# Attention on 64-row halves of the PE array: two heads side by side, a score summed from two products, the maxima from four of six terms

## The chip, the cores and the metric

The kernel runs on one NeuronCore of a Trainium2 chip. Five engines work from queues of their own: TensorE (PE; its weight loads are listed as PEld), VectorE (DVE), ScalarE (ACT), GpSimd (POOL) and SyncE (SP, which only issues DMAs here). They wait for each other through semaphores. The metric is the device time of one execution in microseconds.

## The reference, cut to what matters

The program is a bidirectional Mamba-2 block, then self-attention with a residual, a gate and a routed mixture of experts. The change touches the attention alone. Per batch (2 of them), with 2048 tokens and 16 heads of 16 dimensions each:

```
q, k, v = src @ q_w, src @ k_w, src @ v_w          # float32
q = q * (a learned scale per head) / sqrt(16)
s = q @ k.T                                          # 2048 x 2048 for each head
p = exp(s - max(s)) ; attn = (p @ v) / sum(p)        # softmax
```

A score needs nearly float32 accuracy, while the kernel multiplies in bf16. So q and k are each split into bf16 parts (high, low, lower), and a score is the sum of six products of parts over 16 dimensions: 96 rows of contraction. Three more rows carry the negated row maximum of the query, split in three, against rows of ones, so that the sum comes out as score minus maximum and ACT only has to take exp.

## The kernel before, in words

Heads are taken in 8 groups of 4 (`GROUPS`, two batches by four groups). A group has 4 blocks of 512 queries; a group and a block make a unit, 32 of them (`UNITS`). A unit has 16 steps (`KT`), each over 128 keys, so there are 512 steps. `attention_order` writes out the order of all work as one list, and each engine walks it and does its share; this list alone sets each engine's order. At step t of the list:

- `score` (L1296), in two halves of two heads: for each head one matmul, 99 rows of contraction, 128 keys x 512 queries, into one PSUM bank. Two heads fill one of the two tiles `score_psum` (two banks each). ACT takes the exp of 128x1024 at once (L1350) into `p_exp`. The score of the next step may write the tile when that exp is done (`exped`).
- `max` (L1307), four to a step and 20 steps ahead (`LEAD`): a matmul of 96 rows, 128 queries x 512 keys, for a later unit, whose result DVE reduces to a maximum for each query (L1378). These results go through three single banks, `round_psum`, used in turn, so that a `max` matmul waits until DVE has reduced the one three before it (`bank_read`).
- `weigh` (L1327): p times v for the step before, four heads in four 32-column strips of the array, float32, which PE runs as two passes (8 records).
- rarely, in the same rotation of banks: `turn_rows` (L1315, the maxima turned into rows and sent to `q_stack` by four small DMAs of SP), `turn_out` (L1336, the result of a unit turned back, which DVE divides at L1393 and L1396), `project` (L882) and `scale` (L890), which make q and k of the next group.

The list of one step reads: score half 0, max 0, score half 1, max 1, weigh, max 2, max 3, and then what is due at that step. The first 20 rounds have maxima alone; the last 20 steps have no maxima.

The stacks `q_stack` and `k_stack` hold the parts of four heads, 16 rows for each of the six terms. SP fills them from DRAM (`stack_on_sync`, L963), 12 DMAs for a group, double buffered. `Stacks` builds them; the rows of ones are filled once (L1049).

Of the kernel before, what the change touches and what calls it, by code (L numbers as in the profile page):

```python
# [12 lines left out]
P = 128  # L13
# [4 lines left out]
BLK = 512  # L18
# [794 lines left out]
ROWS = TERMS * HD  # L813
MROWS = 3
HG = 4
# [9 lines left out]
class Stacks:  # L825
# [3 lines left out]
    def __init__(self, nc, sems, scope, srcT):  # L829
        def sb(name, shape, dt=F32):  # L830
# [3 lines left out]
        self.qs = sb("q_stack", [ROWS + MROWS, 2, HG, SEQ], BF16)  # L834
        self.ks = sb("k_stack", [ROWS + MROWS, 2, HG, SEQ], BF16)
# [12 lines left out]
        self.ones_in = sems.dma("ones_fill", [0])  # L848
# [12 lines left out]
                      for s in range(SB)]  # L861
        self.stacked = [sems.dma(f"stack{slot}", [(n, t, kind) for n in range(slot, len(GROUPS), 2)
                                                         for t in range(TERMS) for kind in "qk"]) for slot in range(2)]
# [77 lines left out]
def split_on_sync(nc, sp_, S, n, j):  # L941
    w = HG * HD
    for s, _, p, q in S.blocks(j):
        sp_.wait_ge(*S.rest2.at(n, s))
        if n >= 2:
            sp_.wait_ge(*S.stacked[n % 2].at(n - 2, TERMS - 1, "k"))
        k = slice(w - q.start, 2 * w - q.start)
        for kind, row, of in (("q", 0, q), ("k", w, k)):
            nc.sync.dma_start(S.qk_dram[n % 2, row:row + w, :, s * BLK:(s + 1) * BLK],
                              p[of, :, :]).then_inc(*S.saved[s].up(n, kind))  # L950


def stack_on_sync(nc, sp_, S, n, t, scored):
# [7 lines left out]
    for kind, dst, base, part in (("q", S.qs, 0, Q_TERMS[t]), ("k", S.ks, HG * HD, K_TERMS[t])):  # L961
        rows = S.qk_dram[slot, base:base + HG * HD, part, :].rearrange("(h r) c -> r h c", h=HG)
        nc.sync.dma_start(dst[t * HD:(t + 1) * HD, slot, :, :], rows).then_inc(*S.stacked[slot].up(n, t, kind))  # L963


def residual_and_values(nc, sems, ctx, K, io, mixed, srcT, S, V, src_mv, src_rstd, x1_dram, x1_saved):
# [18 lines left out]
    flat = S.ks[ROWS:, :, :, :].rearrange("p a h c -> p (a h c)")  # L985
# [40 lines left out]
    with nc.Block() as block:  # L1026
# [18 lines left out]
        def _(act):  # L1045
# [3 lines left out]
            nc.scalar.dma_start(heads(flat, flat.shape[1] // P, P),  # L1049
                                over_mid(S.ones, flat.shape[1] // P)).then_inc(*S.ones_in.up(0))  # L1050
# [110 lines left out]
LEAD = KT + 4  # L1161
SPLIT_STEPS = 25


def attention_order():
# [22 lines left out]
    for t in range(-LEAD, total + 4):  # L1188
# [16 lines left out]
def attention(nc, sems, ctx, K, S, V, attn):  # L1205
# [36 lines left out]
    max_row = [sems.dma(f"max_row{i}", [(u, h) for u in range(i, NU, 2) for h in range(HG)]) for i in range(2)]  # L1242
    scored = sems.events("scored", pairs)
# [22 lines left out]
    with nc.Block() as block:  # L1266
        @block.sync
        def _(sp_):
            for what, u, j, i in order:
                if what == "turn_rows":  # L1270
                    n, q = UNITS[u]
                    sp_.wait_ge(*rows_stored.at(u))
                    for h in range(HG):
                        nc.sync.dma_start(qs[ROWS:ROWS + MROWS, n % 2, h, q * BLK:(q + 1) * BLK],
# [7 lines left out]
        def _(pe):  # L1282
            pe.wait_ge(*zero.at(0))
            for step in order:
                what, u, k, i = step
                if what == "score":
                    n, q = UNITS[u]
                    if k == 0 and i == 0:
                        pe.wait_ge(*max_row[u % 2].at(u, HG - 1))
                        if u == 0:  # L1290
                            pe.wait_ge(*S.ones_in.at(0))
                    if (u, k) != (0, 0):
                        pe.wait_ge(*exped.at(*back(u, k, 1), i))
                    for two in range(2):
                        h = i * 2 + two
                        m = nc.tensor.matmul(ebank[i][:, two, :], ks[:, n % 2, h, k * P:(k + 1) * P],  # L1296
                                             qs[:, n % 2, h, q * BLK:(q + 1) * BLK], start=True, stop=True)
                    m.then_inc(*scored.up(u, k, i))
                if what == "max":
                    n, q = UNITS[u]  # L1300
                    h, c = k // CPB, k % CPB
                    at = q * BLK + c * P
                    if q == 0 and k == 0 and i == 0:
                        pe.wait_ge(*S.stacked[n % 2].at(n, TERMS - 1, "k"))
# [64 lines left out]
        def _(ve):  # L1369
            nc.vector.memset(pv[:, :], 0.0).then_inc(*zero.up(0))  # L1370
            for step in order:
                what, u, k, i = step
                if what == "max":
                    h, c = k // CPB, k % CPB
# [3 lines left out]
                    nc.vector.tensor_reduce(mx[:, c * HG + h, i:i + 1], bank[step][:, :], AX_X,  # L1378
# [776 lines left out]
```

## Time and profile before

| | |
|---|---|
| three runs | 2915.46 / 2919.11 / 2919.78 us, median 2919.11 |
| profiled execution | 2916.24 us, its span 2914.4 us |
| mean granted TensorE clock in it | 0.937 |
| PE, DVE, ACT busy | 88%, 74%, 59% of the span |
| attention, scores and maxima together | 910.3 to 2387.3 us of the span (492 steps) |
| attention, last 20 steps without maxima | 2387.3 to 2431.2 us |

The profile is of one execution. In rows of the timeline, a start in us stands first, then the length in us, the engine, the line and operation, the tiles, and how many instructions the row merges (x2, x4). A matmul's length includes the time until its result has left the array, so that two in a row overlap: a row "x2" of 0.60 us with single ones of 0.38 us means that the second began 0.22 us after the first.

### The profile page before, as it was taken

What the parts mean: (1) busy time and instruction counts of PE and PEld (TensorE: products, weight loads), DVE (VectorE), ACT (ScalarE), POOL (GpSimd) and SP (SyncE); (2) the same over time, 40 slices, a digit from 0 to 9 for tenths busy, and PEclk for the clock granted to TensorE, in tenths of its full rate; (3) what the DMA queues carried; (4) which work ended last, traced back from release to release, by engine and by line L of the source; (5) the groups of instructions that cost most, each with busy time, mean ns of one, the idle gap of its engine ahead of it and who ended that gap; (6) DMA issues with size and microseconds to landing.
All of it is one profiled execution on the core that took longest, in us unless ns stands there. A gap on an engine that the chain in (4) does not pass through costs nothing. (4 is left out here: it accounts for less than half of the span.)

```text
span 2914.4 us, 39620 instructions
## 1 busy us (share of the span) xinstructions
PE 2555.6 (88%) x14092; PEld 1117.4 (38%) x14092; DVE 2153.8 (74%) x4254; ACT 1726.9 (59%) x2204; POOL 908.8 (31%) x1040
## 2 busy tenths in 40 slices
PE   6599999998549999999999999999999998829930
PEld 6266666665412333323333333333232323615520
DVE  4477777786728888888888888888888862916638
ACT  2477877775213667676776676766766775203314
POOL 1277777787511111110011101101000001265556
PEclk9799999999767999999999999999999999869975
DMA  3422222221440221303040040220400001049951
GB/s 94 137 85 75 91 87 84 84 87 48 133 65 12 34 33 24 44 18 38 12 55 1 12 55 12 33 24 12 55 2 1 1 1 49 22 180 359 356 196 59
DMA packets 119384, 201.79 MB, mean 69 GB/s; under 512 B 12244, under 2 KB 90964, under 8 KB 114068
## 3 DMA queue, kind: packets, MB, share of 16 engines
q1 hardware_dynamic: 104688, 131.66, 19.3%
q0 software_dynamic: 11808, 64.81, 6.0%
q10 hardware_dynamic: 2691, 2.79, 0.3%
q8 instruction: 112, 1.84, 0.3%
q14 instruction: 85, 0.69, 0.1%
HBM read 163.08 MB, written 35.65 MB: 68 GB/s over the span
## 5 line engine op out<-in xcount | busy, mean ns | idle before, releaser
L1378 DVE TENSOR_REDUCE max_part<-round_psum 128x1 f32<-128x512 f32 x2048 | 1281.5, 684 | 245.3 <-PE round_psum L1307 241.5
L1350 ACT ACTIVATE p_exp<-score_psum 128x1024 f32<-128x1024 f32 x1024 | 992.8, 1022 | 360.3 <-PE score_psum L1296 360.1
L1307 PE MATMUL round_psum<-k_stack,q_stack 96*128 96x512 bf16 x2048 | 714.4, 389 | 43.6 <-DMA k_stack<-qk_rows 39.6
L1296 PE MATMUL score_psum<-q_stack,k_stack 99*128 99x512 bf16 x2048 | 611.1, 380 | 1.6 <-DMA q_stack<-max_rows 0.8
L1327 PE MATMUL pv_psum<-p_exp,values 128*17 128x512 f32 x4096 | 539.5, 598 | 0.0
L1307 PEld LDWEIGHTS round_psum<-k_stack,q_stack 96*128 96x128 bf16 x2048 | 158.5, 97 | 623.4 <-DVE max_part L1378 385.3
L563 PE MATMUL rot<-tokens_t,w_in 128*128 128x512 f32 x576 | 274.4, 605 | 32.1 <-DVE bc_conv L701 28.9
L1296 PEld LDWEIGHTS score_psum<-q_stack,k_stack 99*128 99x128 bf16 x2048 | 195.0, 98 | 259.4 <-issue 23.9
L1411 POOL CAST max_parts<-max_neg 128x16 bf16<-128x16 f32 x96 | 20.4, 213 | 702.5 <-DVE max_neg L1384 671.2
L770 POOL TENSOR_TENSOR decay<-cum_rows_in,scan_cum 128x1024 f32<-128x1024 f32 x64 | 121.4, 1898 | 125.2 <-DMA cum_rows_in<-cum_rows 62.5
L923 POOL TENSOR_SCALAR q_scale<-q_scale 128x512 f32<-128x512 f32 x16 | 9.9, 620 | 470.3 <-ACT q_scale L905 470.3
L693 DVE SCALAR_TENSOR_TENSOR rot<-conv_in,chan,rot 128x512 f32<-128x512 f32 x160 | 120.5, 753 | 43.6 <-ACT rot L626 40.3
L563 PEld LDWEIGHTS rot<-tokens_t,w_in 128*128 128x128 f32 x576 | 104.7, 193 | 125.0 <-issue 87.9
L1327 PEld LDWEIGHTS pv_psum<-p_exp,values 128*17 128x17 f32 x4096 | 68.0, 95 | 217.4 <-issue 215.2
L612 PE MATMUL rows_psum<-w_out,y_gated 128*128 128x256 f32 x512 | 126.3, 389 | 0.0
L1861 ACT ACTIVATE expert_g<-e_g,expert_w 128x128 f32<-128x128 f32 x156 | 58.7, 456 | 97.1 <-PE e_g L1833 97.1
L660 ACT ACTIVATE decay<-decay 128x1024 f32<-128x1024 f32 x64 | 67.5, 1055 | 74.1 <-POOL decay L770 73.6
L1825 PE MATMUL e_h<-expert_w,expert_xt 128*128 128x512 f32 x156 | 78.7, 628 | 24.8 <-ACT expert_xt L1853 18.3
L612 PEld LDWEIGHTS rows_psum<-w_out,y_gated 128*128 128x128 f32 x512 | 92.4, 190 | 9.9
L1875 DVE TENSOR_TENSOR expert_h<-e_h,expert_b 128x512 f32<-128x512 f32 x39 | 27.0, 692 | 87.8 <-PE e_h L1825 87.8
L715 DVE TENSOR_TENSOR x_dt<-xt_psum,scan_dt 128x512 f32<-128x512 f32 x64 | 43.9, 687 | 59.5 <-PE xt_psum L576 59.5
L900 ACT COPY qk_raw<-round_psum 128x512 f32<-128x512 f32 x28 | 16.4, 586 | 114.8 <-PE round_psum L882 114.8
(241 smaller groups left out, 3356.0 us busy)
## 6 DMA issues: line engine op xcount, KB each, us to landing
cum_rows_in<-cum_rows SPq DMA_DIRECT2D x64, 512.0 KB, 3.8
cum_pairs_in<-cum_rows SPq DMA_DIRECT2D x120, 128.0 KB, 3.6
qk_rows<-qk_parts SPq DMA_DIRECT2D x64, 192.0 KB, 3.1
q_stack<-qk_rows SPq DMA_DIRECT2D x48, 256.0 KB, 14.4
k_stack<-qk_rows SPq DMA_DIRECT2D x48, 256.0 KB, 16.1
expert_rows<-zeros SPq DMA_DIRECT2D x2, 2496.0 KB, 17.6
expert_x<-expert_rows SPq DMA_DIRECT2D x39, 128.0 KB, 7.9
expert_results<-expert_out SPq DMA_DIRECT2D x39, 128.0 KB, 5.2
```

The costliest lines, as they stand in the source:

```text
L563: m = nc.tensor.matmul(bank[n, c][:, :], w_in[:, k, col:col + P], xnT[:, k, span(block_at(n) * BLK, BLK, d)], start=(k == 0), stop=(k == K ...
L612: m = nc.tensor.matmul(rows_bank[:, 0:D], yg[:, two, c, :], w_out[d][:, c, :], start=False, stop=(c == CI - 1), skip_group_check=True)
L660: nc.scalar.activation(M[:, two, :], M[:, two, :], ACT.Abs).then_inc(*act_own.up())
L693: nc.vector.scalar_tensor_tensor(t[:, :], pre[:, c, i:i + BLK], tap(d, c, i), t[:, :], ALU.mult, ALU.add).then_inc(*own.up())
L770: nc.gpsimd.tensor_tensor(heads(M[:, two, :], NH, P), heads(cum[:, q % 2, :], NH, P), over_last(scan_of("cum", d, q), P), ALU.subtract).th ...
L1296: m = nc.tensor.matmul(ebank[i][:, two, :], ks[:, n % 2, h, k * P:(k + 1) * P], qs[:, n % 2, h, q * BLK:(q + 1) * BLK], start=True, stop=True)
L1307: nc.tensor.matmul(bank[step][:, :], qs[0:ROWS, n % 2, h, at:at + P], ks[0:ROWS, n % 2, h, i * BLK:(i + 1) * BLK], start=True, stop=True). ...
L1327: m = nc.tensor.matmul(pv[h * 32:h * 32 + VW, :], V[:, b * KT + k, g * HG + h, :], pt[:, (k * 2 + h // 2) % 4, h % 2, :], start=(k == 0), ...
L1350: nc.scalar.activation(pt[:, (k * 2 + i) % 4, :, :], ebank[i][:, :, :], ACT.Exp).then_inc(*exped.up(u, k, i))
L1378: nc.vector.tensor_reduce(mx[:, c * HG + h, i:i + 1], bank[step][:, :], AX_X, ALU.max).then_inc(*maxed.up(u, k, i))
L1825: m = nc.tensor.matmul(hp[two][:, :], xT[:, two, k, :], W[:, s, k * FF:(k + 1) * FF], start=(k == 0), stop=(k == KD - 1))
L1861: e = nc.scalar.activation(gT[:, two, c, :], gp[two][:, c * P:(c + 1) * P], ACT.Gelu, scale=W[:, s, o + c:o + c + 1], bias=W[:, s, o + FT ...
```

## The change

Contraction is now over 64-row halves of the array. Four of the six terms of a head (64 rows, "main") lie in one half, the other two terms and the three rows of the maximum (35 rows, "rest") in the other half. Even heads have main in rows 0 to 63, odd heads in rows 64 to 127, and rest in the opposite half. So a main of an even and a main of an odd head use different halves of the array, and so do two rests.

- A score is two matmuls, `main` (start) and later `score` (the rest, which adds to the same bank). A tile of two heads takes two mains and two rests, 8 matmuls to a step where there were 4. `score` waits for its `main` by a new event.
- A `max` matmul uses the 64 main rows alone. `max_at` numbers the maxima so that those of an even and an odd head alternate.
- The order of a step is now: main 0, max 0, max 1, score 0, main 1, max 2, max 3, score 1, weigh, and what is due. In the last 20 steps it is main 0, main 1, score 0, score 1, weigh.
- The stacks are filled with 24 DMAs of half the size for a group, the rows of ones with 8 DMAs where there was one.

```diff
@@ the rows @@
-ROWS = TERMS * HD
 MROWS = 3
+MAIN = 4 * HD
+REST = (TERMS - 4) * HD
+MAIN_AT = [slice(0, MAIN), slice(MAIN, 2 * MAIN)]
+REST_AT = [slice(MAIN, MAIN + REST + MROWS), slice(0, REST + MROWS)]
+MROWS_AT = [slice(at.stop - MROWS, at.stop) for at in REST_AT]
+def term_rows(t, odd):
+    first = MAIN_AT[odd].start + t * HD if t < 4 else REST_AT[odd].start + (t - 4) * HD
+    return slice(first, first + HD)
+def max_at(k, i):
+    p, rest = divmod(k, 2 * CPB)
+    return 2 * p + i % 2, rest // 2, 2 * (rest % 2) + i // 2
@@ stack_on_sync @@
-        rows = S.qk_dram[slot, base:base + HG * HD, part, :].rearrange("(h r) c -> r h c", h=HG)
-        nc.sync.dma_start(dst[t * HD:(t + 1) * HD, slot, :, :], rows).then_inc(*S.stacked[slot].up(n, t, kind))
+        rows = S.qk_dram[slot, base:base + HG * HD, part, :].rearrange("(h two r) c -> two r h c", two=2, r=HD)
+        for odd in range(2):
+            nc.sync.dma_start(dst[term_rows(t, odd), slot, odd::2, :],
+                              rows[odd]).then_inc(*S.stacked[slot].up(n, t, kind, odd))
@@ residual_and_values, on ACT's queue @@
-            nc.scalar.dma_start(heads(flat, flat.shape[1] // P, P),
-                                over_mid(S.ones, flat.shape[1] // P)).then_inc(*S.ones_in.up(0))
+            for slot in range(2):
+                for h in range(HG):
+                    nc.scalar.dma_start(heads(S.ks[MROWS_AT[h % 2], slot, h, :], SEQ // P, P),
+                                        over_mid(S.ones, SEQ // P)).then_inc(*S.ones_in.up(slot, h))
@@ attention_order @@
         for half in range(2):
             if scoring:
+                yield "main", u, k, half
+            if ahead:
+                yield "max", mu, mk, 2 * half
+                yield "max", mu, mk, 2 * half + 1
+            if scoring and ahead:
                 yield "score", u, k, half
-            if ahead:
-                yield "max", mu, mk, half
+        if scoring and not ahead:
+            yield "score", u, k, 0
+            yield "score", u, k, 1
         if weighing:
             yield "weigh", *divmod(t - 1, KT), 0
-        if ahead:
-            yield "max", mu, mk, 2
-            yield "max", mu, mk, 3
@@ attention, on PE @@
+                if what == "main":
+                    n, q = UNITS[u]
+                    if (u, k) != (0, 0):
+                        pe.wait_ge(*exped.at(*back(u, k, 1), i))
+                    for odd in range(2):
+                        h, rows = i * 2 + odd, MAIN_AT[odd]
+                        m = nc.tensor.matmul(ebank[i][:, odd, :], ks[rows, n % 2, h, k * P:(k + 1) * P],
+                                             qs[rows, n % 2, h, q * BLK:(q + 1) * BLK], start=True, stop=False)
+                    m.then_inc(*main_in.up(u, k, i))
                 if what == "score":
...
-                    if (u, k) != (0, 0):
-                        pe.wait_ge(*exped.at(*back(u, k, 1), i))
-                    for two in range(2):
-                        h = i * 2 + two
-                        m = nc.tensor.matmul(ebank[i][:, two, :], ks[:, n % 2, h, k * P:(k + 1) * P],
-                                             qs[:, n % 2, h, q * BLK:(q + 1) * BLK], start=True, stop=True)
+                    pe.wait_ge(*main_in.at(u, k, i))
+                    for odd in range(2):
+                        h, rows = i * 2 + odd, REST_AT[odd]
+                        m = nc.tensor.matmul(ebank[i][:, odd, :], ks[rows, n % 2, h, k * P:(k + 1) * P],
+                                             qs[rows, n % 2, h, q * BLK:(q + 1) * BLK], start=False, stop=True)
                     m.then_inc(*scored.up(u, k, i))
                 if what == "max":
...
-                    h, c = k // CPB, k % CPB
+                    h, c, keys = max_at(k, i)
...
-                    nc.tensor.matmul(bank[step][:, :], qs[0:ROWS, n % 2, h, at:at + P],
-                                     ks[0:ROWS, n % 2, h, i * BLK:(i + 1) * BLK], start=True,
+                    rows = MAIN_AT[h % 2]
+                    nc.tensor.matmul(bank[step][:, :], qs[rows, n % 2, h, at:at + P],
+                                     ks[rows, n % 2, h, keys * BLK:(keys + 1) * BLK], start=True,
                                      stop=True).then_inc(*summed.up(u, k, i))
```

What this does to PE's order, first inside a step in the steady stretch. The names are the tiles with their bank numbers: `round_psum` is written by a max (L1307 before, L1347 now), `score_psum` by a score (L1296 before; now L1323 for main and L1335 for the rest), `pv_psum` by weigh. Before:

```order
L1307 MATMUL round_psum2<-k_stack,q_stack 128x512
L1307 MATMUL round_psum0<-k_stack,q_stack 128x512
L1296 MATMUL score_psum0<-q_stack,k_stack 128x512 x2
L1307 MATMUL round_psum1<-k_stack,q_stack 128x512
L1296 MATMUL score_psum1<-q_stack,k_stack 128x512 x2
L1307 MATMUL round_psum2<-k_stack,q_stack 128x512
L1327 MATMUL pv_psum<-p_exp,values 17x512 x4
L1307 MATMUL round_psum0<-k_stack,q_stack 128x512
```

And the same place now, from one main to the next step's:

```order
L1323 MATMUL score_psum0<-q_stack,k_stack 128x512 x2
L1347 MATMUL round_psum2<-k_stack,q_stack 128x512
L1347 MATMUL round_psum0<-k_stack,q_stack 128x512
L1335 MATMUL score_psum0<-q_stack,k_stack 128x512 x2
L1323 MATMUL score_psum1<-q_stack,k_stack 128x512 x2
L1347 MATMUL round_psum1<-k_stack,q_stack 128x512
L1347 MATMUL round_psum2<-k_stack,q_stack 128x512
L1335 MATMUL score_psum1<-q_stack,k_stack 128x512 x2
L1367 MATMUL pv_psum<-p_exp,values 17x512 x4
L1323 MATMUL score_psum0<-q_stack,k_stack 128x512 x2
```

Before, two maxima stood behind weigh and two were spread in front of it; now all four stand in front of weigh, and the first and the fourth of a step use the same bank (2 here).

SP's queue where the first group's stacks are filled, before (the last of 12 rows and what follows):

```order
L963 DMA q_stack<-qk_rows 16x4x2048
L963 DMA k_stack<-qk_rows 16x4x2048
L1026 UNCONDITIONAL_BRANCH
L1267 UNCONDITIONAL_BRANCH
L1274 DMA q_stack<-max_rows 3x512 x4
```

And now:

```order
L979 DMA q_stack<-qk_rows 16x2x2048 x2
L979 DMA k_stack<-qk_rows 16x2x2048 x2
L1042 UNCONDITIONAL_BRANCH
L1298 UNCONDITIONAL_BRANCH
L1305 DMA q_stack<-max_rows 3x512 x4
```

Each DMA has become two of half the heads; nothing else moved in this queue.

## Rows read from the trace of the kernel before

**Rows 1.** The page: busy time by engine, and the maxima's reduction.

```profile
PE 2555.6 (88%) x14092; PEld 1117.4 (38%) x14092; DVE 2153.8 (74%) x4254; ACT 1726.9 (59%) x2204; POOL 908.8 (31%) x1040
...
L1378 DVE TENSOR_REDUCE max_part<-round_psum 128x1 f32<-128x512 f32 x2048 | 1281.5, 684 | 245.3 <-PE round_psum L1307 241.5
```

**Rows 2.** Windows: busy time in stretches, granted clock, DMA share, GB/s.

```profile
854.00:910.00 56.00, 51.69 (x96) 11.12 (x94) 47.67 (x80) 3.48 (x6) 6.42 (x10) 0.59 0.00 1
...
910.30:2387.30 1477.00, 1477.00 (x8263) 447.69 (x8264) 1260.80 (x2150) 1031.37 (x1137) 134.70 (x243) 1.00 0.16 24
2387.30:2431.20 43.90, 42.65 (x254) 8.29 (x252) 1.75 (x8) 39.55 (x43) 1.08 (x5) 1.00 0.00 1
```

**Rows 3.** Timeline of one plain step, from 1803.17 to 1805.99.

```profile
1803.17 0.11 PEld L1307 LDWEIGHTS round_psum<-k_stack,q_stack 96*128 96x128 bf16 x2 [0.85 <-DVE max_part L1378]
1803.17 0.60 PE L1307 MATMUL round_psum<-k_stack,q_stack 96*128 96x512 bf16 x2
...
1803.60 2.48 DVE L1378 TENSOR_REDUCE max_part<-round_psum 128x1 f32<-128x512 f32 x4 [0.34 <-PE round_psum L1307]
1803.61 0.60 PE L1296 MATMUL score_psum<-q_stack,k_stack 99*128 99x512 bf16 x2
...
1804.25 1.94 ACT L1350 ACTIVATE p_exp<-score_psum 128x1024 f32<-128x1024 f32 x2 [0.89 <-PE score_psum L1296]
...
1804.70 0.38 PE L1307 MATMUL round_psum<-k_stack,q_stack 96*128 96x512 bf16 x1
1805.01 0.13 PEld L1327 LDWEIGHTS pv_psum<-p_exp,values 128*17 128x17 f32 x8 [0.43 <-issue]
...
1805.99 0.10 PEld L1307 LDWEIGHTS round_psum<-k_stack,q_stack 96*128 96x128 bf16 x1 [0.85 <-DVE max_part L1378]
```

**Rows 4.** Timeline of the first rounds, maxima alone.

```profile
859.85 4.26 DVE L1378 TENSOR_REDUCE max_part<-round_psum 128x1 f32<-128x512 f32 x7
...
860.58 0.10 PEld L1307 LDWEIGHTS round_psum<-k_stack,q_stack 96*128 96x128 bf16 x1 [0.49 <-DVE max_part L1378]
```

**Rows 5.** Timeline of a step with turn_out.

```profile
1408.20 0.60 PE L1336 MATMUL round_psum<-const_f,pv_out 128*128 128x128 f32 x4
...
1408.64 0.60 PE L1296 MATMUL score_psum<-q_stack,k_stack 99*128 99x512 bf16 x2
...
1409.39 0.25 DVE L1393 RECIPROCAL rden<-round_psum 128x16 f32<-128x16 f32 x1
...
1410.21 1.28 DVE L1378 TENSOR_REDUCE max_part<-round_psum 128x1 f32<-128x512 f32 x2
```

**Rows 6.** Timeline of the Mamba part: a 64-row matmul and the next on 128 rows.

```profile
426.03 0.22 PE L573 MATMUL gb_psum<-const_f,b_t 64*128 64x64 f32 x1
...
426.18 0.42 PEld L576 LDWEIGHTS xt_psum<-const_f,x_conv 128*128 128x128 f32 x4
```

**Rows 7.** Timeline of the last steps, no maxima.

```profile
2403.15 3.89 ACT L1350 ACTIVATE p_exp<-score_psum 128x1024 f32<-128x1024 f32 x4 [0.86 <-PE score_psum L1296]
...
2407.09 0.12 PEld L1296 LDWEIGHTS score_psum<-q_stack,k_stack 99*128 99x128 bf16 x2 [0.32 <-ACT p_exp L1350]
2407.31 3.89 ACT L1350 ACTIVATE p_exp<-score_psum 128x1024 f32<-128x1024 f32 x4 [0.27 <-PE score_psum L1296]
```

**Rows 8.** The first group's stacks: last issue, DMA share, PE's wait.

```profile
829.13 0.43 SPq L963 DMA_DIRECT2D k_stack<-qk_rows  x1
...
824.00:854.00 30.00, 0.17 (x1) 0.14 (x2) 0.48 (x1) 0.00 (x0) 0.00 (x0) 0.50 0.93 105
...
853.84 2.58 PE L1307 MATMUL round_psum<-k_stack,q_stack 96*128 96x512 bf16 x5 [39.56 <-DMA k_stack<-qk_rows]
```

**Rows 9.** Timeline, PE: two tiles of 64x64, and the full array.

```profile
1428.40 1.88 PE L882 MATMUL round_psum<-tokens_t,w_qk 128*128 128x512 f32 x4
...
2034.72 1.08 PE L890 MATMUL round_psum<-qk_raw,w_sc 64*64 64x512 f32 x4
```

**Rows 10.** Timeline of the first scores, at the lower clock.

```profile
911.10 0.63 PE L1307 MATMUL round_psum<-k_stack,q_stack 96*128 96x512 bf16 x1
...
911.52 1.06 PE L1296 MATMUL score_psum<-q_stack,k_stack 99*128 99x512 bf16 x2
...
911.77 0.69 DVE L1378 TENSOR_REDUCE max_part<-round_psum 128x1 f32<-128x512 f32 x1 [0.85 <-PE round_psum L1307]
```

More of the change, by code:

```diff
@@ L833, in __init__ @@
         self.srcT = srcT
-        self.qs = sb("q_stack", [ROWS + MROWS, 2, HG, SEQ], BF16)
-        self.ks = sb("k_stack", [ROWS + MROWS, 2, HG, SEQ], BF16)
+        self.qs = sb("q_stack", [P, 2, HG, SEQ], BF16)
+        self.ks = sb("k_stack", [P, 2, HG, SEQ], BF16)
         self.w_qk = sb("w_qk", [P, KD, NG, 3 * HG * HD])
@@ L847, in __init__ @@
         self.one = sems.events("ones_row_ready", [0])
-        self.ones_in = sems.dma("ones_fill", [0])
+        self.ones_in = sems.dma("ones_fill", [(slot, h) for slot in range(2) for h in range(HG)])
         self.projected = sems.events("qk_projected", blocks)
@@ L861, in __init__ @@
                       for s in range(SB)]
-        self.stacked = [sems.dma(f"stack{slot}", [(n, t, kind) for n in range(slot, len(GROUPS), 2)
-                                                         for t in range(TERMS) for kind in "qk"]) for slot in range(2)]
+        self.stacked = [sems.dma(f"stack{slot}", [(n, t, kind, odd) for n in range(slot, len(GROUPS), 2)
+                                                         for t in range(TERMS) for kind in "qk" for odd in range(2)]) for slot in range(2)]
     def blocks(self, j):
@@ L945, in split_on_sync @@
         if n >= 2:
[L946 removed]
+            sp_.wait_ge(*S.stacked[n % 2].at(n - 2, TERMS - 1, "k", 1))
         k = slice(w - q.start, 2 * w - q.start)
@@ L1242, in attention @@
     max_row = [sems.dma(f"max_row{i}", [(u, h) for u in range(i, NU, 2) for h in range(HG)]) for i in range(2)]
+    main_in = sems.events("main_scored", [step[1:] for step in order if step[0] == "main"])
     scored = sems.events("scored", pairs)
@@ L1290, in _ @@
                         if u == 0:
-                            pe.wait_ge(*S.ones_in.at(0))
-                    if (u, k) != (0, 0):
-                        pe.wait_ge(*exped.at(*back(u, k, 1), i))
-                    for two in range(2):
-                        h = i * 2 + two
-                        m = nc.tensor.matmul(ebank[i][:, two, :], ks[:, n % 2, h, k * P:(k + 1) * P],
-                                             qs[:, n % 2, h, q * BLK:(q + 1) * BLK], start=True, stop=True)
+                            pe.wait_ge(*S.ones_in.all())
+                    pe.wait_ge(*main_in.at(u, k, i))
[3 more added lines that the diff above has]
+                                             qs[rows, n % 2, h, q * BLK:(q + 1) * BLK], start=False, stop=True)
                     m.then_inc(*scored.up(u, k, i))
@@ L1373, in _ @@
                 if what == "max":
-                    h, c = k // CPB, k % CPB
+                    h, c, keys = max_at(k, i)
                     ve.wait_ge(*summed.at(u, k, i))
@@ L1377, in _ @@
                         ve.wait_ge(*negated.at(u - 1))
-                    nc.vector.tensor_reduce(mx[:, c * HG + h, i:i + 1], bank[step][:, :], AX_X,
+                    nc.vector.tensor_reduce(mx[:, c * HG + h, keys:keys + 1], bank[step][:, :], AX_X,
                                             ALU.max).then_inc(*maxed.up(u, k, i))
```

5 lines of the change are left out of this document (2 added, 3 removed).

## The prediction, made before the changed kernel ran

> **What bounds the kernel now.** I read the page first [rows 1]: PE is busy 88% of the span, DVE 74%, ACT 59%. The windows place this in time [rows 2]: from 910.3 to 2387.3 us, half of the span, PE is busy without a gap at a granted clock of 1.00, while DVE works 1260.8 and ACT 1031.4 of 1477.0 us. These are 492 steps of scores with maxima; the change touches little outside them. The timeline of one step shows the order behind these sums [rows 3]. A step is 2.82 us, from one weight load of the third max (1803.17) to the next (1805.99). PE's eight bf16 matmuls of scores and maxima follow each other every 0.22 us (the row x2 of 0.60 us against single ones of 0.38), 1.74 us in all. The float32 weigh takes the rest: 0.31 us from the start of the last max (1804.70) to weigh's load (1805.01), of which 0.22 is that matmul's own slot and 0.09 is lost, and 0.98 us from there to the next bf16 load. DVE does four reductions in 2.48 us and waits 0.34 for PE; ACT does two exps in 1.94 us and waits 0.89. So PE sets the pace, and nothing else is within 0.3 us of it.
>
> **The sum of work after the change.** If two matmuls on different halves run at the same time, the twelve bf16 matmuls of a step are six pairs: 6 x 0.22 = 1.30 us, and with weigh 1.30 + 0.09 + 0.98 = 2.37 us. DVE's 2.48 us would be the bound, 0.34 us below today, or 167 us over 492 steps. This is the tempting sum. It leaves out the order, so I follow the waits.
>
> **The loop through the three banks.** A max matmul waits until DVE has reduced the max three before it. All four of a step now stand in front of weigh, and the fourth uses the first one's bank (the order of banks 2, 0, 1, 2 in the changed step). So from max 0 of one step to max 0 of the next there is a chain without slack:
> - max 0 starts; DVE begins its reduction 0.43 us later (1803.17 to 1803.60 [rows 3]).
> - That reduction takes 0.69 us (0.68 on average [rows 1]) and PE's load follows 0.05 us behind it. In [rows 4] seven reductions take 4.26 us, so they start every 0.60 us; the first ends at 860.53, and the load comes at 860.58. Max 3 thus starts 1.18 us after max 0.
> - PE goes in order: the rests of half 1 stand behind max 3, 0.22 us; then 0.31 us to weigh's load, 0.99 us to main 0 of the next step, and, as its load can't be fetched early, 0.23 us to max 0.
> Sum: 1.18 + 0.22 + 0.31 + 0.99 + 0.23 = 2.92 us, against 2.825 now. In it PE stands idle some 0.5 us between max 2 and max 3 (main 1 and max 2 are through 0.65 us after max 0, max 3 may start at 1.18), and DVE then waits 0.43 us a step (4 reductions are over 2.49 us after the first begins), more than its 0.34 today. Before, weigh stood between two maxima and two maxima, and the spread hid DVE's answer. The PE time saved is spent waiting, and 0.10 us more. Price: 0.095 x 492 = +47 us. Two other chains have slack: exp of half 1 must end before main 1; the rests of half 1 start 1.40 us after max 0, exp follows 0.42 later and lasts 1.02, so it is done at 2.84, and main 1 comes at 3.37. The new wait of a rest for its main (0.38 us long plus 0.05) is met when two pairs, 0.44 us, have passed; it costs some 0.02 where PE has slack anyhow.
>
> **turn_out.** Thirty times in these steps four transposes come behind weigh, 0.44 us [rows 5]. DVE then spends 0.82 us (1409.39 to 1410.21) on the division. Before, its slack and the two maxima in hand took this up. Now the transposes stand behind weigh, DVE's answer comes late, and the first reduction of the next step starts 0.29 us later than PE's max would let it: last transpose 0.33 + 0.06 behind weigh's end, 0.32 to DVE, 0.82 of work, against 0.65 + 0.23 + 0.43 for max 0's result. Such a step costs 0.87 us over a plain one instead of 0.44: 0.43 x 30 = +13 us.
>
> **Array modes.** From the 64-column transpose of L573 at 426.03 (64 float32 columns, about 0.06 us of streaming) to the load at 426.18 some 0.09 us is lost, as before weigh in [rows 3]; both are places where the used rows or columns of the array change between a half or a strip and the whole [rows 3, 6]. In a plain step there are two such places before (into weigh, out of it) and two after. But turn_rows, turn_out, project and scale used to sit among 128-row matmuls and now sit between weigh and a 64-row matmul: one more place each. With a load that can't be fetched early I take 0.15 us for each, 69 of them beside turn_out: +10 us; bounds 0 and 0.3 us each, 0 to 21 us.
> The Trainium skill (TensorEngine Tiling (Array Packing), section Key Properties) says that changing the tiling mode, not just the tile, drains TensorE. The trace agrees where it can: 0.09 us at each. By that rule the change to 64-row tiling would not be free of cost at these places; without it the 10 us fall away.
>
> **The last 20 steps.** Here ACT and PE alternate: four exps in 4.16 us (2403.15 to 2407.31 [rows 7]), 2.08 us a step. Now main 1 waits for exp 1, and both rests stand behind main 1. Chain: exp's end to the load 0.05 (2407.04 to 2407.09 [rows 7]), main 1 0.23, rests to exp 0.43, two exps 1.94: 2.65 us. That is 0.57 x 19 = +11 us.
>
> **The loads of the stacks.** Only the first group's are waited for: PE stands until 853.84, 24 us after the last issue at 829.13, with the DMA engines 93% busy at 105 GB/s [rows 8]. 24 issues of 0.47 us instead of 12 take 11 us, still inside the transfer. The bytes are the same. Nothing in the trace shows writes that alternate between two sets of partitions; bounds are 12 us less (as fast as SP can issue) and 6 us more (all added issues in front). I take 0, by the DMA share. The eight fills of ones instead of one (1.4 us of ACT's queue then) lie in a stretch where ACT idles; 0. The first rounds of maxima stay at DVE's 0.60 us each [rows 4].
>
> **Do halves pair at all?** The trace has no two matmuls on different row halves over the same 128 columns. The nearest is L890: two 64x64 tiles, four records in 1.08 us, where four full ones take 1.88 us [rows 9]; so two go at once there. Serial is the other end: 0.22 us more for each of six pairs. I take pairing, by the nearest row.
> The Trainium skill (TensorE: Matmul & The Clock Gate, section Measured speedup vs the span model) gives 3.07 times for four row tiles, not 4. No row here shows it. As an estimate from that page, a pair that took 1.30 times a single matmul would add 0.13 us to the loop (two pairs stand in it), 64 us in all.
>
> **The forecast.** 47 + 13 + 10 + 11 = +81 us on the profiled 2916.2 us: 2997 us; the median of the runs is 3 us above that execution, so 3000 us. Its own range, with 0.04 us a step of error in the loop (20 us), the modes (11) and the stacks (12), is 2965 to 3045 us. I give it 0.67.
>
> **Rivals.**
> - *Faster: DVE becomes the bound and the loop does not bite.* For: both sums of work are below 2.5 us, and DVE waits for PE today. Then a step is 2.48 to 2.6 us, -170 to -110 us, and with the other terms (34 us) 2780 to 2840 us. Against: it needs the chain from max 0 to max 0 to be 0.4 us shorter than its measured links. The point from which the sign turns is a plain step of 2.75 us. 0.10, and 0.03 for ending within 0.2% of before, which is about what a measurement of this kernel can tell from no change.
> - *Pairs overlap only in part.* With 0.32 us a pair, the loop is 1.28 + 0.22 + 0.32 + 0.09 + 0.98 + 0.32 = 3.21 us: +190 us, with the rest 3140 us. 0.09.
> - *The halves do not run together.* Twelve bf16 slots of 0.22 and weigh: 2.61 + 1.07 = 3.68 us, +421 us, and with the other terms about 3380 us. The change would then not do what it says. Against it stands [rows 9]. 0.06.
> - *The clock falls.* In the first rounds, where PE does one max in 0.60 us, the granted clock is 0.59 on average, and 1.00 in the steps and even in the last 20 [rows 2]. PE will now pause 0.5 us in each step. At the lower of the two levels, 1.2 GHz, slots are 0.43 us and max to reduction 0.67 (911.10 to 911.52, to 911.77 [rows 10]); with float32 slots doubled as well the loop is 0.67 + 0.74 + 0.43 + 0.52 + 1.84 + 0.43 = 4.6 us. A tenth of the steps at that level is +84 us (3080), all of them +840 us. 0.05.
>
> **Numbers.** Slower by over 0.2% holds the forecast and the last three: 0.67 + 0.09 + 0.06 + 0.05 = 0.87; same 0.03; faster 0.10. The range that should hold 8 in 10 reaches from 2940 (a loop a little shorter than its links say) to 3130 (part of the partly overlapping case and of a clock that falls now and then).
>
> **What would show it.** Right: a plain step of 2.92 us; the load of the fourth max 0.05 us behind the end of the first one's reduction; four reductions of 2.48 us with 0.43 us of DVE idle before the first; mains, maxima and rests starting a few ns apart in twos; PE's busy share below 90% in the steady stretch; 2.65 us a step at the end. Wrong: reductions back to back with no wait for PE (the first rival), bf16 matmuls 0.22 us apart within a pair (the third), or lengths of 0.63 us for them (the last).

## The result, and the profile after

The changed kernel takes 2972.99 us (median of 4 runs, 2972.41 to 2976.52) against 2917.74 (2915.46 to 2919.78): ratio 1.0192, interval 1.0174 to 1.021. It is slower by 55 us, about 2%: the interval lies clear of 1, with 1.02 inside it. Forecast were 3000 us, with a range of 2940 to 3130. The profiled execution is 2972.57 us, its span 2970.7.

The page of the kernel after, its busy times and the four groups that answer to those of before:

```profile
PE 2555.8 (86%) x16140; PEld 992.7 (33%) x16140; DVE 2144.3 (72%) x4254; ACT 1784.9 (60%) x2204; POOL 908.8 (31%) x1040
...
L1418 DVE TENSOR_REDUCE max_part<-round_psum 128x1 f32<-128x512 f32 x2048 | 1270.0, 683 | 278.3 <-PE round_psum L1347 278.1
...
L1347 PE MATMUL round_psum<-k_stack,q_stack 64*128 64x512 bf16 x2048 | 606.8, 387 | 92.3 <-DMA k_stack<-qk_rows 34.8
...
L1335 PE MATMUL score_psum<-q_stack,k_stack 35*128 35x512 bf16 x2048 | 499.7, 385 | 0.0
L1323 PE MATMUL score_psum<-q_stack,k_stack 64*128 64x512 bf16 x2048 | 397.4, 383 | 8.8 <-ACT p_exp L1390 8.8
```

PE's busy time in the whole span did not move against [rows 1], 2555.6 to 2555.8 us, though the twelve bf16 matmuls of a step could now go in six slots of 0.22 us instead of eight. That is a warning about this column: a matmul counts as busy until its result is out (0.38 us, for a slot of 0.22), and of a pause behind it only the rest is seen. The timeline of one plain step, from main 0 (L1323) to the next step's, shows where the slots went; columns as in [rows 3]:

```profile
1801.26 0.13 PEld L1367 LDWEIGHTS pv_psum<-p_exp,values 128*17 128x17 f32 x8 [0.43 <-ACT p_exp L1390]
...
1802.25 0.39 PE L1323 MATMUL score_psum<-q_stack,k_stack 64*128 64x512 bf16 x2
...
1802.48 0.38 PE L1347 MATMUL round_psum<-k_stack,q_stack 64*128 64x512 bf16 x2
...
1802.70 0.39 PE L1335 MATMUL score_psum<-q_stack,k_stack 35*128 35x512 bf16 x2
...
1802.89 2.48 DVE L1418 TENSOR_REDUCE max_part<-round_psum 128x1 f32<-128x512 f32 x4 [0.42 <-PE round_psum L1347]
1802.93 0.38 PE L1323 MATMUL score_psum<-q_stack,k_stack 64*128 64x512 bf16 x2
...
1803.15 0.87 PE L1347 MATMUL round_psum<-k_stack,q_stack 64*128 64x512 bf16 x2
1803.63 0.09 PEld L1347 LDWEIGHTS round_psum<-k_stack,q_stack 64*128 64x128 bf16 x1 [0.60 <-DVE max_part L1418]
...
1803.64 0.60 PE L1335 MATMUL score_psum<-q_stack,k_stack 35*128 35x512 bf16 x2
1804.17 0.13 PEld L1367 LDWEIGHTS pv_psum<-p_exp,values 128*17 128x17 f32 x8 [0.43 <-ACT p_exp L1390]
```

Pairs: "x2" in 0.39 us, where two matmuls took 0.60 before. Then the break: max 2 and max 3 are merged to 0.87 us, because max 2 starts at 1803.15 and max 3's load comes only at 1803.63, 0.05 us behind the end of the reduction of max 0 (1802.89 + 0.69). Without that wait max 3 would have started beside max 2; it starts 0.48 us later. In the first 0.22 of these PE streams max 2 on one half alone, in the other 0.26 it stands idle, and of them the busy column sees 0.11. So the twelve matmuls take seven slots and a pause: max 2, and then max 3, go without a partner. DVE idles 0.42 us in each step, against 0.34 in [rows 3]. From weigh's load to weigh's load (1801.26 and 1804.17) it is 2.91 us; the median over the steps is 2.909, against 2.824 before.

The windows of the two stretches, against [rows 2] (columns as there), from the first scores on, and of the last 20 steps:

```profile
906.80:2432.00 1525.20, 1469.90 (x10218) 322.05 (x10219) 1250.33 (x2147) 1088.02 (x1136) 134.56 (x243) 1.00 0.13 23
2432.00:2487.60 55.60, 46.33 (x344) 9.97 (x342) 2.20 (x8) 41.19 (x44) 1.09 (x5) 1.00 0.00 1
```

The granted clock stayed at 1.00, at 2.4 GHz, through the new pauses. PE is no longer busy throughout: 96.4% of the first stretch (1469.90 of 1525.20 us), where it was all of it. Where the span's 56 us come from, read from the starts of weigh (medians and sums of both traces):

| | forecast | measured |
|---|---|---|
| plain step, 2.824 to 2.909 us, x 491 | +47 | +42 |
| turn_out steps, over a plain one 0.44 before, 0.87 now, x 30 | +13 | +13 |
| project +5, turn_rows -6.6, scale -1.4 | +10 | -3 |
| last 20 steps, without maxima | +11 | +9 |
| up to the first weigh | 0 | -5 |

### The profile page after: what moved, and what is told of

It reads as the page before. It is cut to its first block and busy times, and to the rows that moved or that the text cites. A ratio compares the mean times of both kernels' runs of the same rounds, so it can differ in the third digit from the quotient of the medians.

```text
span 2970.7 us, 43819 instructions
## 1 busy us (share of the span) xinstructions
PE 2555.8 (86%) x16140; PEld 992.7 (33%) x16140; DVE 2144.3 (72%) x4254; ACT 1784.9 (60%) x2204; POOL 908.8 (31%) x1040
## 5 line engine op out<-in xcount | busy, mean ns | idle before, releaser
L1390 ACT ACTIVATE p_exp<-score_psum 128x1024 f32<-128x1024 f32 x1024 | 1044.9, 1024 | 394.1 <-PE score_psum L1335 338.1
L1347 PE MATMUL round_psum<-k_stack,q_stack 64*128 64x512 bf16 x2048 | 606.8, 387 | 92.3 <-DMA k_stack<-qk_rows 34.8
L1335 PE MATMUL score_psum<-q_stack,k_stack 35*128 35x512 bf16 x2048 | 499.7, 385 | 0.0
L1323 PE MATMUL score_psum<-q_stack,k_stack 64*128 64x512 bf16 x2048 | 397.4, 383 | 8.8 <-ACT p_exp L1390 8.8
L1347 PEld LDWEIGHTS round_psum<-k_stack,q_stack 64*128 64x128 bf16 x2048 | 150.6, 95 | 439.2 <-DVE max_part L1418 323.7
L1323 PEld LDWEIGHTS score_psum<-q_stack,k_stack 64*128 64x128 bf16 x2048 | 100.2, 94 | 403.8 <-issue 318.9
L1335 PEld LDWEIGHTS score_psum<-q_stack,k_stack 35*128 35x128 bf16 x2048 | 103.0, 93 | 173.2 <-PE score_psum L1323 160.8
```

The source lines that it names most:

```text
L1323: m = nc.tensor.matmul(ebank[i][:, odd, :], ks[rows, n % 2, h, k * P:(k + 1) * P], qs[rows, n % 2, h, q * BLK:(q + 1) * BLK], start=True, ...
L1335: m = nc.tensor.matmul(ebank[i][:, odd, :], ks[rows, n % 2, h, k * P:(k + 1) * P], qs[rows, n % 2, h, q * BLK:(q + 1) * BLK], start=False, ...
L1347: nc.tensor.matmul(bank[step][:, :], qs[rows, n % 2, h, at:at + P], ks[rows, n % 2, h, keys * BLK:(keys + 1) * BLK], start=True, stop=True ...
L1390: nc.scalar.activation(pt[:, (k * 2 + i) % 4, :, :], ebank[i][:, :, :], ACT.Exp).then_inc(*exped.up(u, k, i))
```

## The experiments

All of them are compared by the median of the plain steps and by the whole time. Only experiments 2 and 3 leave work out; before_max64 takes its maxima from four of six terms, as the changed kernel does.

**1. maxima_behind.** One move in the changed kernel's list: maxima 2 and 3 behind score 1.

```diff
         for half in range(2):
             if scoring:
                 yield "main", u, k, half
-            if ahead:
-                yield "max", mu, mk, 2 * half
-                yield "max", mu, mk, 2 * half + 1
+            if ahead and half == 0:
+                yield "max", mu, mk, 0
+                yield "max", mu, mk, 1
             if scoring and ahead:
                 yield "score", u, k, half
+        if ahead:
+            yield "max", mu, mk, 2
+            yield "max", mu, mk, 3
```

> The changed kernel with one move in its list: maxima 2 and 3 of a step come behind score 1 instead of in front of it (main 0, max 0, max 1, score 0, main 1, score 1, max 2, max 3, weigh). Same work, same banks, same halves. Theory A (the chain from max 0 through its reduction to max 3 and back sets the step): max 3 no longer waits with score 1 behind it; PE's own sum is left, 6 x 0.22 + 0.22 for score 1, which must wait for main 1, + 0.09 + 0.98 = about 2.69 us a plain step against 2.91, about 2865 us in all. Theory B (the step is long because work on halves or the changes of array mode cost PE more than full-array work): the same work in nearly the same order stays at 2.9 us, about 2973 us.

Measured: 2876.33 us (2874.60 to 2876.59), ratio to before 0.9853 (0.9836 to 0.9869), and 2.691 us a plain step. The same work in nearly the same order is 97 us faster. Its timeline, one step from weigh's end on:

```profile
1802.98 0.38 PE L1350 MATMUL round_psum<-k_stack,q_stack 64*128 64x512 bf16 x2
...
1803.39 2.48 DVE L1421 TENSOR_REDUCE max_part<-round_psum 128x1 f32<-128x512 f32 x4 [0.23 <-PE round_psum L1350]
...
1803.88 0.10 PEld L1338 LDWEIGHTS score_psum<-q_stack,k_stack 35*128 35x128 bf16 x2 [0.56 <-PE score_psum L1326]
1803.88 0.39 PE L1338 MATMUL score_psum<-q_stack,k_stack 35*128 35x512 bf16 x2
1803.90 0.33 PEld L1350 LDWEIGHTS round_psum<-k_stack,q_stack 64*128 64x128 bf16 x2
1804.11 0.41 PE L1350 MATMUL round_psum<-k_stack,q_stack 64*128 64x512 bf16 x2
1804.46 0.13 PEld L1370 LDWEIGHTS pv_psum<-p_exp,values 128*17 128x17 f32 x8 [0.23 <-issue]
```

Max 2 starts at 1804.11, 1.13 us behind max 0, and max 3 only 0.03 us behind it. The wait in front of score 1 is now that for its own main (0.45 us behind main 1), which the changed order had hidden.

The two loads of max 2 and 3 are merged in one row that ends at 1804.23, so the second, of 0.09 us, begins at 1804.14. That is 0.05 us behind the end of max 0's reduction (1803.39 + 0.69), so the loop through the banks still sets this step, by some 0.03 us; only score 1 no longer stands in it. Its links here are 1.16 from max 0 to the load of max 3, 0.32 to weigh's load, 0.98 to main 0 and 0.23 to max 0: 2.69 us, the step before less one slot (2.909 - 0.22). The sum of PE's own work that the expectation gives for 2.69 makes 2.61 when added up; the 2.69 was right and its working was not. Theory B is excluded all the same: it allowed 2.9.

**2 and 3. after_half_reduce, before_half_reduce.** One link of the chain made shorter, in both kernels: each reduction over 256 of 512 columns.

```diff
-                    nc.vector.tensor_reduce(mx[:, c * HG + h, keys:keys + 1], bank[step][:, :], AX_X,
+                    nc.vector.tensor_reduce(mx[:, c * HG + h, keys:keys + 1], bank[step][:, 0:BLK // 2], AX_X,
```

The same slice is taken in the kernel before, at its own line of the reduction.

> The changed kernel with each maximum taken over 256 of its 512 columns (half of the keys are left out of the maximum), so that a reduction takes about 0.42 us instead of 0.69 (0.22 us is the row of the 64-column reduction, 0.68 that of 512 columns). PE's work and order are unchanged. Theory A: the reduction stands in the chain once, so a plain step loses 0.27 us: 2.64 us, about 2840 us in all. Theory B (PE's own cost): 2.91 us a step, no change.

> The kernel before with the same cut: each maximum over 256 of 512 columns. Theory A says that its order hides DVE's answer entirely: a plain step stays at 2.82 us and the time at 2917 us within 5 us. If DVE's length mattered before as well, it would fall by up to 0.27 us a step, to about 2790 us.

Measured, one run each: 2823.98 us and 2898.96 us. The first reduction of a step fell from 0.692 to 0.425 us. The changed kernel's plain step fell from 2.909 to 2.642 us, by 0.267, the length taken from one reduction, not from four. DVE now idles 1.21 us in a step, and max 3's load still waits for max 0's reduction:

```profile
1802.68 1.10 DVE L1418 TENSOR_REDUCE max_part<-round_psum 128x1 f32<-128x256 f32 x3 [1.21 <-PE round_psum L1347]
...
1803.16 0.09 PEld L1347 LDWEIGHTS round_psum<-k_stack,q_stack 64*128 64x128 bf16 x1 [0.33 <-DVE max_part L1418]
```

The kernel before stayed at 2.824 us a step. Its whole time fell by some 19 us all the same, where within 5 us was expected (and the changed kernel came out 16 us below its 2840); it is in the first 20 rounds, where maxima stand alone and DVE sets the pace. The first weigh starts at 896.66 us instead of 915.8. In the kernel before, ten reductions now take what seven took in [rows 4]:

```profile
859.68 4.21 DVE L1378 TENSOR_REDUCE max_part<-round_psum 128x1 f32<-128x256 f32 x10
```

**4. same_half.** All heads laid out alike, so that two heads need the same half.

```diff
-MAIN_AT = [slice(0, MAIN), slice(MAIN, 2 * MAIN)]
-REST_AT = [slice(MAIN, MAIN + REST + MROWS), slice(0, REST + MROWS)]
+MAIN_AT = [slice(0, MAIN), slice(0, MAIN)]
+REST_AT = [slice(MAIN, MAIN + REST + MROWS), slice(MAIN, MAIN + REST + MROWS)]
```

> The changed kernel with all four heads laid out alike: main in rows 0 to 63, rest in rows 64 to 98, for even and odd heads. Two mains, two rests or two maxima then need the same half, and only a main or max behind a rest may overlap it. If pairs on different halves run together in the changed kernel and pairs on one half do not, slots of 0.22 us follow each other: with the overlap of rests and what follows them about 3.14 us a plain step (3.68 if nothing overlaps), 3090 to 3350 us in all. If the pairing was not what filled the changed kernel's steps, it stays near 2.91 us.

Measured, one run: 3086.28 us, 3.125 us a plain step. Two mains on one half, from its timeline:

```profile
1804.84 0.60 PE L1323 MATMUL score_psum<-q_stack,k_stack 64*128 64x512 bf16 x2
...
1805.28 0.59 PE L1347 MATMUL round_psum<-k_stack,q_stack 64*128 64x512 bf16 x2
```

The row of 0.60 us stands where the changed kernel has 0.39: 0.22 us between two matmuls on one half, 3 to 4 ns on different halves. So the pairing is real, and at full value: in the changed kernel pairs that need not wait follow each other every 0.22 to 0.23 us.

**5. weigh_between.** Weigh between the two pairs of maxima again.

```diff
-        for half in range(2):
-            if scoring:
-                yield "main", u, k, half
-            if ahead:
-                yield "max", mu, mk, 2 * half
-                yield "max", mu, mk, 2 * half + 1
-            if scoring and ahead:
-                yield "score", u, k, half
-        if scoring and not ahead:
+        if scoring:
+            yield "main", u, k, 0
+            yield "main", u, k, 1
             yield "score", u, k, 0
             yield "score", u, k, 1
+        if ahead:
+            yield "max", mu, mk, 0
+            yield "max", mu, mk, 1
         if weighing:
             yield "weigh", *divmod(t - 1, KT), 0
+        if ahead:
+            yield "max", mu, mk, 2
+            yield "max", mu, mk, 3
```

> The changed kernel with the list of a step written as main 0, main 1, score 0, score 1, max 0, max 1, weigh, max 2, max 3 (the last 20 steps as in the changed kernel). Weigh again stands between two maxima and two maxima, as in the kernel before. Theory A: the banks bind no more (max 0 to max 3 is 0.22 + 0.09 + 0.98 = 1.3 us apart, DVE's answer takes 1.18), DVE's four reductions are 2.48 us, and what is left is ACT's chain of the last 20 steps: two exps 1.94, 0.05 to the load, main 1 0.23, the rests to exp 0.43 = 2.65 us a plain step; 2855 us in all, below both kernels. If the banks or DVE still bound it, 2.9 us a step. If the chain through main 1 did not bind either, 2.5 us a step, 2780 us.

Measured: 2852.87 us (2851.62 to 2855.64), ratio 0.9784 (0.9768 to 0.9801), 2.647 us a plain step. The next bound is the one expected, main 1's wait for exp 1:

```profile
1811.67 1.94 ACT L1390 ACTIVATE p_exp<-score_psum 128x1024 f32<-128x1024 f32 x2 [0.71 <-PE score_psum L1335]
...
1812.99 0.10 PEld L1347 LDWEIGHTS round_psum<-k_stack,q_stack 64*128 64x128 bf16 x2 [0.85 <-DVE max_part L1418]
...
1813.66 0.10 PEld L1323 LDWEIGHTS score_psum<-q_stack,k_stack 64*128 64x128 bf16 x2 [0.55 <-ACT p_exp L1390]
```

Both exps end at 1813.61 and the load of main 1 follows at 1813.66.

**6. weigh_between_tail.** As experiment 5, and in the last 20 steps score 0 in front of main 1. The edit is shown against experiment 5.

```diff
             yield "main", u, k, 0
-            yield "main", u, k, 1
-            yield "score", u, k, 0
+            if ahead:
+                yield "main", u, k, 1
+                yield "score", u, k, 0
+            else:
+                yield "score", u, k, 0
+                yield "main", u, k, 1
             yield "score", u, k, 1
```

> As weigh_between, and in the last 20 steps the order is main 0, score 0, main 1, score 1, weigh. There score 0 waits 0.44 us for its main, but not for exp 1 any more: PE's own chain 0.45 + 0.22 + 0.45 + 0.22 + 0.09 + 0.98 = 2.41 us a step instead of 2.65, so 4 to 5 us less than weigh_between. If the chain exp 1, main 1, score 0 is not what sets those steps, no difference.

Measured: 2849.04 us (2847.54 to 2851.71), ratio 0.9772 (0.9756 to 0.9788), and these steps take 2.436 us instead of 2.647 (medians). The twenty together take 49.8 us instead of 52.7, so the edit brought 2.9 us, not the 4 to 5 expected: four of them took 2.53 to 3.02 us, and the first of experiment 5 had taken 2.43. The medians of the two kernels lie 3.8 us apart and their runs touch; the two profiled executions differ by 5.0, of which 3.9 lie in front of the first weigh, in the loads of the stacks (experiment 8), which this edit does not touch. What is shown is the length of these steps, not a gain in the whole time.

**7. before_max64.** In the kernel before, only the maxima's contraction shortened: one part of the change alone.

```diff
-                    nc.tensor.matmul(bank[step][:, :], qs[0:ROWS, n % 2, h, at:at + P],
-                                     ks[0:ROWS, n % 2, h, i * BLK:(i + 1) * BLK], start=True,
+                    nc.tensor.matmul(bank[step][:, :], qs[0:4 * HD, n % 2, h, at:at + P],
+                                     ks[0:4 * HD, n % 2, h, i * BLK:(i + 1) * BLK], start=True,
```

> The kernel before, only that the maxima are taken from the first 64 rows (four of the six products), in the order and with the full-height scores of before: one part of the change alone. A step then has six places where the used part of the array changes (whole to half around each of the three groups of maxima, and weigh's two) instead of two. If each costs 0.09 us, a plain step is 2.82 + 4 x 0.09 = 3.18 us, +177 us, about 3095 us. If a 64-row matmul between 99-row ones costs nothing of its own, 2.82 us and 2917 us.

Measured, one run: 3125.54 us, 3.231 us a plain step, +0.407 for four more changes of mode (places where PE goes over from matmuls on the whole array to such on a half or a strip, or back): 0.10 us each. From its timeline:

```profile
1800.03 0.61 PE L1296 MATMUL score_psum<-q_stack,k_stack 99*128 99x512 bf16 x2
1800.57 0.09 PEld L1307 LDWEIGHTS round_psum<-k_stack,q_stack 64*128 64x128 bf16 x1 [0.42 <-DVE max_part L1378]
1800.57 0.39 PE L1307 MATMUL round_psum<-k_stack,q_stack 64*128 64x512 bf16 x1
...
1800.88 0.13 PEld L1327 LDWEIGHTS pv_psum<-p_exp,values 128*17 128x17 f32 x8 [0.23 <-ACT p_exp L1350]
```

Two scores are through 0.44 us after 1800.03, and the 64-row max starts at 0.54. Fewer rows in one matmul of a mixed sequence are not a saving but a loss of 209 us against the kernel before, run beside it (2916.59); the maxima and the scores had to change together.

**8. before_split_loads.** The kernel before with the stacks' 12 loads cut into 24, to the same rows.

```diff
-        nc.sync.dma_start(dst[t * HD:(t + 1) * HD, slot, :, :], rows).then_inc(*S.stacked[slot].up(n, t, kind))
+        for odd in range(2):
+            nc.sync.dma_start(dst[t * HD:(t + 1) * HD, slot, odd::2, :],
+                              rows[odd]).then_inc(*S.stacked[slot].up(n, t, kind, odd))
...
```

`rows` is split into even and odd heads as in the changed kernel, and the waits for the loads count 24 of them (left out here).

> The kernel before with the 12 loads of a group's stacks cut into 24 of half the heads each, to the same partitions as before. In the changed kernel the time from the first issue of the first group to PE's first max fell from 29.8 to 25.1 us. If that came from writing to two sets of partitions, it stays at 29.8 us here; if from smaller DMAs, it is about 25 us here too. The whole time stays within 5 us of 2917 us in either case.

Measured, one run: 2919.54 us, and 29.7 us from the first issue at 825.47 to the first max:

```profile
855.12 3.17 PE L1309 MATMUL round_psum<-k_stack,q_stack 96*128 96x512 bf16 x6 [39.39 <-DMA k_stack<-qk_rows]
```

So smaller DMAs alone bring nothing. same_half says the same, with 29.4 us: its 24 loads alternate between the heads but not between sets of partitions. The four profiles with one set of partitions have 29.4 to 29.9 us beside this one; the six with the changed kernel's layout have 24.0 to 25.8 us, and one of them, weigh_between_tail, 19.8. So the two sets are what made it faster; how, and why once by 10 us, is open.

**9. rows_behind_weigh.** turn_rows directly behind weigh. The edit is shown against experiment 6.

```diff
             yield "weigh", *divmod(t - 1, KT), 0
+        yield from (step for step in due.get(t, []) if step[0] == "turn_rows")
         if ahead:
             yield "max", mu, mk, 2
             yield "max", mu, mk, 3
-        yield from due.get(t, [])
+        yield from (step for step in due.get(t, []) if step[0] != "turn_rows")
```

> As weigh_between_tail, only that turn_rows (31 times) comes directly behind weigh, in front of max 2, instead of at the end of the step between max 3 and main 0. Its matmuls have 12 columns, weigh's 17. In the changed kernel, where it stood behind weigh, it made its step 0.204 us longer; in weigh_between_tail, where it stands between 64-row matmuls, 0.442. If the array's mode is a strip of 32 columns for both, so that no change of mode lies between them, these steps get 0.24 us shorter, 7 us in all (2842 us). If the 0.24 us came from the banks or from DVE in the other list, no difference (2849 us).

Measured: 2844.52 us (median of 5, 2843.41 to 2847.38), ratio 0.9745 (0.9732 to 0.9758). The 26 steps with turn_rows alone cost 0.244 us over a plain one instead of 0.442 (medians): 0.20 us less, where 0.24 was expected, which is two changes of mode of 0.10. The gain in the trace from first to last step with maxima is 5 us, not 7. Four times turn_rows and project fall into one step, and that step became dearer, 2.55 us over a plain one instead of 2.27. There turn_rows now goes before project in the rotation of banks, and project waits until ACT has copied the turned rows out of its bank:

```profile
1410.13 0.56 ACT L1401 COPY max_rows<-round_psum 12x512 bf16<-12x512 bf16 x1
...
1410.74 0.30 PEld L897 LDWEIGHTS round_psum<-tokens_t,w_qk 128*128 128x128 f32 x2 [0.51 <-ACT max_rows L1401]
```

The ratio intervals of kernels 6 and 9 touch, but the steps differ as said. This is the fastest version, 2.5% below the kernel before and 4.3% below the changed one.

## Why the prediction was right, point by point

- *PE sets the pace before.* Right: before_half_reduce left the step at 2.824 us.
- *The loop through the three banks.* Right, and shown twice: shortening one link by 0.27 us shortened the step by 0.267 (experiment 2), and moving two matmuls out of the loop brought 2.691 us against 2.69 worked out (experiment 1). The term was 0.095 us a step and measured 0.085. Most of the difference is in the first link: max 0 to the load of max 3 took 1.158 us, not 1.18, since DVE began 0.414 us behind max 0 instead of 0.43; 0.536, 0.987 and 0.226 us follow, against 0.53, 0.99 and 0.23. (The links as written add up to 2.93, not 2.92.)
- *PE's pause.* Misread, with no effect on the sum. The prediction has PE idle some 0.5 us between max 2 and max 3, with max 2 through 0.65 us after max 0. That is when main 1 is through; max 2 starts at 0.68 and its slot ends at 0.90, so the pause is 0.26 us. For the same reason one of its signs did not come: PE's share was to fall below 90% in the steady stretch and was 96.4%. The other signs did: 0.05 us from reduction to load, DVE's 0.42 us of idle before 2.48 us of work, pairs 3 to 4 ns apart.
- *turn_out.* The price is right: 0.87 us over a plain step, measured 0.866. It is the way over the transposes and the division to the next reduction (1.53 us) less the usual way over main 0 (0.66). The 0.29 us by which that reduction was to start too late does not follow from the links written beside it, which give 0.22 (1.53 - 1.31); in the trace it is 0.29, since main 0's load comes 0.59 us behind weigh's end and not 0.65.
- *Array modes.* The mechanism is right (before_max64: 0.10 us for each place), the term was mis-sized: +10 us forecast, -3 measured. I had written "one more place each" for all insertions. project behaved so (1.91 instead of 1.72 us over a plain step; forecast 0.15 more, measured 0.20). But turn_rows, with 12 columns, stands directly behind weigh with 17, and both use a strip of the array: the place between them costs nothing, and the one between weigh and main is paid in a plain step too. And before, among 128-row matmuls, its 12 columns had already cost two places, which the prediction left out: that is the 0.22 us gained. scale, in tiles of 64x64, had cost two as well and costs one more than a plain step now: 0.10 us gained. In the kernel before, turn_rows begins 0.10 us after the 0.44 us of two maxima, and the scores 0.10 us after its own 0.22:

```profile
1393.21 0.60 PE L1307 MATMUL round_psum<-k_stack,q_stack 96*128 96x512 bf16 x2
...
1393.75 0.39 PE L1315 MATMUL round_psum<-const_ident_bf,max_parts 128*12 128x128 bf16 x4
1394.07 0.11 PEld L1296 LDWEIGHTS score_psum<-q_stack,k_stack 99*128 99x128 bf16 x2
```

  In the kernel after:

```profile
1403.80 1.05 PE L1367 MATMUL pv_psum<-p_exp,values 128*17 128x512 f32 x8
1404.67 0.39 PE L1355 MATMUL round_psum<-const_ident_bf,max_parts 128*12 128x128 bf16 x4
1404.99 0.39 PE L1323 MATMUL score_psum<-q_stack,k_stack 64*128 64x512 bf16 x2
```

  Weigh began at 1403.80 in that step, so turn_rows follows 0.87 us later, where a main follows 0.98 us after weigh's load. Experiment 9 confirms it from the other side.
- *The last 20 steps.* The chain is right: 2.65 us forecast, 2.647 measured, and experiment 6 cut it where it was said to run. The price was 9 us instead of 11, since the twenty steps of the kernel before took 2.16 us each and not the 2.08 of the two in [rows 7].
- *The loads of the stacks.* Taken as 0 between -12 and +6 us, measured -4.7 from issue to first max, inside the bounds. The DMA share of 93% that I argued from did not mean that the engines could go no faster: in the changed kernel they moved 122 GB/s where it was 105 [rows 8], at a share of 0.89:

```profile
824.00:850.00 26.00, 0.27 (x2) 0.14 (x3) 0.48 (x1) 0.00 (x0) 0.00 (x0) 0.50 0.89 122
```

- *Pairing.* Taken at full value from the nearest row, and it is (same_half). The Trainium skill's 3.07 times for four tiles (TensorE: Matmul & The Clock Gate, section Measured speedup vs the span model) is no price for pairs in a stream: the 1.30 of a single matmul that I drew from it would be 0.29 us a pair, an estimate, and pairs follow each other every 0.22 to 0.23 us. The Trainium skill's rule that changing the tiling mode drains the engine (TensorEngine Tiling (Array Packing), section Key Properties) agrees with 0.10 us a place here.
- *The clock.* It did not fall: 1.00 granted, with a PE pause of 0.26 us in every step.
- *The faster rival* needed a plain step below 2.75 us. The work allows it and the order does not: that is experiment 1.
- *The 27 us between 3000 and 2973.* 13 are the array modes, 5 the plain step, 5 the loads and 2 the last steps, all on the same side, and the rest is what the median was expected to lie above the profiled execution.

## What to carry to other kernels

Adding up each engine's work says what a change may bring; whether it does is decided by the chain of waits through the smallest ring of buffers. When a step is reordered, follow one buffer round: here four results through three banks, all in front of the longest block of PE, turned a possible saving of 0.45 us of PE time into a loss of 0.085 us, and moving two lines of the list turned it into a gain of 0.13. A matmul of fewer rows did not pay while its neighbours used the whole array (+0.41 us a step in experiment 7); it paid once they were split into halves too.

## What the hardware showed that was not expected

- A change of array mode cost 0.10 us (experiment 7), and a matmul of 12 columns behind one of 17 cost none (0.87 us from weigh's start to the next matmul instead of 0.98). Setting turn_rows there saved 0.20 us in each of 26 steps (experiment 9). That both count as one strip of the array is what I read from this; no run tried other widths.
- Loads that alternate between two sets of partitions went faster than as many loads of the same bytes to one set: 19.8 to 25.8 us in six profiles against 29.4 to 29.9 in five. Why is open.
- The record of a matmul's start can come before its half is free: rests of half 1 begin with an even head, on the half on which max 3 runs, and the first is recorded a few ns behind max 3 (load at 1803.63, rests' row at 1803.64). The second rest, whose half is free, starts only 0.22 us later (the row x2 is 0.60 us long), and the whole group takes the time of two slots; so I read this as an early record and not as two matmuls on one half. No run tested it.
